# Final sums of half of the tokens by TensorE in PSUM, expert 60 on the first accumulator, and the last routing interleaved with the shared expert

## The diff under test

Three things change. `SERIAL` falls from 4 to 2, so that expert 60 adds into the first accumulator. In the last routing, the steps of the shared expert are set in another order on TensorE, VectorE and ScalarE, and the routing weights of the last two tiles are stored by SyncE's queue in place of ScalarE's. At the end, the chunks 4 to 7 (tiles 8 to 15) are summed in PSUM: TensorE leaves the last two shared outputs there, and adds the residual, the gated first and the gated second accumulator by matmuls with the identity (float32); VectorE only multiplies those chunks by the gate, ScalarE copies the sums out, and SyncE's queue stores all chunks.

```diff
-SERIAL = 4
+SERIAL = 2
+        SUMMED = 8
+        SUM_BANK = dict(zip(range(SUMMED, NT), (2, 4, 3, 5, 6, 7, 0, 1)))
+        ON_PE = range(SUMMED // TPF, NF)
+        ON_DVE = range(SUMMED // TPF)
+        STORE_ORDER = 4, 5, 0, 6, 7, 1, 2, 3
...
# SyncE
+            begin, n = ROUTES[NR - 1]
+            sp.wait_ge(s_wts, NR)
+            sp.dma_start(h2_dram[begin * P:(begin + n) * P, D:D + E].rearrange("(t p) e -> p t e", p=P),
+                         wts[:, 0:n, :]).then_inc(s_wts_out, 16)
...
-            for c in range(NF):
+            for c in (*ON_PE, *ON_DVE):
                 sp.dma_start(acc_b[:, c, :, :], av[1][:, TPF * c:TPF * c + TPF, :]).then_inc(s_acc_b[c], 16)
+            ov = out.rearrange("(t p) n -> p t n", p=P)
+            for c in STORE_ORDER:
+                if c in ON_PE:
+                    sp.wait_ge(s_copied, TPF * (c + 1) - SUMMED)
+                else:
+                    sp.wait_ge(s_fin, c + 1)
+                sp.dma_start(ov[:, TPF * c:TPF * c + TPF, :], xres[:, TPF * c:TPF * c + TPF, :]).then_inc(s_out, 16)
...
# ScalarE
             step(0, 0)
-            store_weights(4)
-            for n in range(1, FRONT - 2):
-                step(n, n % 2)
-                if n <= 2:
-                    for half in range(2):
-                        weigh(13 + n, half)
+            step(1, 1)
+            gates(3, 1)
+            rows_hi(4, 0)
+            for half in range(2):
+                weigh(14, half)
+            hidden_hi(3, 1)
+            for half in range(2):
+                weigh(15, half)
+            step(3, 1)
...
-            ov = out.rearrange("(t p) n -> p t n", p=P)
-            for c in range(NF):
-                act.wait_ge(s_fin, c + 1)
-                act.dma_start(ov[:, TPF * c:TPF * c + TPF, :], xres[:, TPF * c:TPF * c + TPF, :]).then_inc(s_out, 16)
+            for t in range(SUMMED, NT):
+                act.wait_ge(s_sum, t - SUMMED + 1)
+                act.activation(xtile(t), ps[:, SUM_BANK[t], :], ACT.Copy).then_inc(s_copied, 1)
...
# TensorE (down_last is down without its stop, into the banks of SUM_BANK)
             down(1, 1, sh_d_hi[0], sh_d_lo[0])
+            up(3, 1, sh_gu_hi, sh_gu_lo)
+            turn_shared(4)
+            down(2, 0, sh_d_hi[0], sh_d_lo[0])
+            up_first(4, 0, sh_gu_hi, sh_gu_lo)
             pe.wait_ge(s_posr, 5)
-            for n in range(2, FRONT - 2):
-                up(n + 1, 1 - n % 2, sh_gu_hi, sh_gu_lo)
-                place(12 + n)
-                turn_shared(n + 2)
-                down(n, n % 2, sh_d_hi[n // (NSH // B)], sh_d_lo[n // (NSH // B)])
+            place(14)
+            up_second(4, 0, sh_gu_hi, sh_gu_lo)
+            up_third(4, 0, sh_gu_hi, sh_gu_lo)
+            turn_shared(5)
+            place(15)
+            down(3, 1, sh_d_hi[0], sh_d_lo[0])
...
-            for p in range(2):
-                down(LAST + p, p, sh_d_hi[B - 1], sh_d_lo[B - 1])
+            pe.wait_ge(s_ya, LAST)
+            pe.wait_ge(s_yd, LAST)
+            down_last(FRONT, 0)
+            pe.wait_ge(s_xa, LAST + 2)
+            pe.wait_ge(s_xd, LAST + 2)
+            down_last(FRONT + 1, 1)
+
+            def add_to(t, what, start, stop):
+                return pe.matmul(ps[:, SUM_BANK[t], :], ident, what, start=start, stop=stop)
+
+            pe.wait_ge(s_hidden, LAST + 4)
+            for t in range(SUMMED, NT):
+                add_to(t, xtile(t), t < FRONT * HALVES, False)
+            for c in ON_PE:
+                pe.wait_ge(s_gated_a, c - ON_PE[0] + 1)
+                for k in range(TPF):
+                    add_to(TPF * c + k, first_part(c)[:, k, :], False, False)
+            for c in ON_PE:
+                pe.wait_ge(s_gated_b, c - ON_PE[0] + 1)
+                for k in range(TPF):
+                    add_to(TPF * c + k, second_part(c)[:, k, :], False, True).then_inc(s_sum, 1)
...
# VectorE
             shared_out(0, 0)
+            hidden(2, 0)
             for n in range(18, COUNTED):
                 route(4, n)
-            hidden(2, 0)
-            for n in range(COUNTED, ROUTED):
+            rows_lo(3, 1)
+            for n in range(COUNTED, 28):
                 route(4, n)
+            hidden_lo(2, 0)
+            shared_out(1, 1)
+            for n in range(28, ROUTED):
+                route(4, n)
+            hidden(3, 1)
             hot(14, 0)
             hot(14, 1)
-            rows_lo(3, 1)
-            hidden_lo(2, 0)
-            shared_out(1, 1)
-            hidden(3, 1)
+            rows_lo(4, 0)
+            shared_out(2, 2)
             collect(14)
             hot(15, 0)
             hot(15, 1)
-            rows_lo(4, 0)
             hidden_lo(3, 1)
-            shared_out(2, 2)
             hidden(4, 0)
             collect(15)
             finish_slots()
...
             add_gated(1, s_acc_a, first_part(1))
-            add_gated(2, s_acc_a, first_part(2))
             hidden(LAST + 1, 1)
             hidden_lo(LAST + 1, 1)
-            shared_out(FRONT, LAST)
+            for c in ON_PE:
+                gated(c, s_acc_a, first_part(c)).then_inc(s_gated_a, 1)
+            add_gated(2, s_acc_a, first_part(2))
             add_gated(3, s_acc_a, first_part(3))
-            add_gated(4, s_acc_a, first_part(4))
-            shared_out(FRONT + 1, LAST + 1)
-            for c in range(5, NF):
-                add_gated(c, s_acc_a, first_part(c))
-            dve.drain()
-            for c in range(NF):
+            for c in ON_PE:
+                gated(c, s_acc_b, second_part(c)).then_inc(s_gated_b, 1)
+            for c in ON_DVE:
                 add_gated(c, s_acc_b, second_part(c)).then_inc(s_fin, 1)
```

More of the change, by code:

```diff
@@ L300, in build_program @@
         s_fin = sem("s_fin")
+        s_gated_a, s_gated_b, s_sum, s_copied = (sem("s_" + n) for n in ("gated_a", "gated_b", "sum", "copied"))
         s_yfree = sem("s_yfree")
@@ L1337, in down, with down_last @@
                 last.then_inc(s_dn, 1)
+            def down_last(n, p):
+                w_hi, w_lo = sh_d_hi[B - 1], sh_d_lo[B - 1]
+                pe.wait_ge(s_hid, n + E + 1)
+                products = ((hid_hi[p][0:IA, 0, :], w_hi[0:IA, 0, :]), (hid_hi[p][:, 1, :], w_hi[:, 1, :]),
+                            (hid_hi[p][0:IA, 0, :], w_lo[:, :]), (hid_lo[p][0:IA, 0, :], w_hi[0:IA, 0, :]),
+                            (hid_lo[p][:, 1, :], w_hi[:, 1, :]))
+                for h in range(HALVES):
+                    for k, (left, w) in enumerate(products):
+                        last = pe.matmul(ps[:, SUM_BANK[n * HALVES + h], :], left[:, h * P:(h + 1) * P], w, start=(k == 0), stop=False)
+                last.then_inc(s_dn, 1)
             def turn_shared(n):
@@ L1913, in _ @@
             shared_out(3, 3)
+            for p in range(2):
+                dve.wait_ge(s_h2_out[p], 16 * (NT // 2))
             dve.wait_ge(s_wts_out, 16 * NR)
@@ L1934, in expert_step, with gated @@
                 weighted(e, p)
+            def gated(c, arrived, part):
+                dve.wait_ge(arrived[c], 16)
+                return dve.tensor_tensor(part, part, gb[:, c // (NF // B), :].unsqueeze(1).to_broadcast([P, TPF, D]), ALU.mult)
             def add_gated(c, arrived, part):
-                dve.wait_ge(arrived[c], 16)
-                dve.tensor_tensor(part, part, gb[:, c // (NF // B), :].unsqueeze(1).to_broadcast([P, TPF, D]), ALU.mult)
+                gated(c, arrived, part)
                 dve.drain()
```

## The computation

```python
h = _layernorm(x, axis=-1) * (1 + cb) + sb          # 2048 tokens, width 512
logits = h @ router_weight.T                        # 64 experts, in 8 groups
topk_idx, topk_w = ...                              # 8 experts of the best 4 groups
buf = zeros((E, CAP, H)).at[flat_e, p].add(x[rows] * valid[:, None])     # CAP = 256
y = einsum('eci,eih->ech', silu(buf @ w_gate) * (buf @ w_up), w_down)    # inner width 176
moe_out = zeros((n, H)).at[rows].add(y[flat_e, p] * (topk_w * valid)[:, None])
x = x + gb * (moe_out + (silu(h @ sh_gate) * (h @ sh_up)) @ sh_down)
```

## Baseline

| | |
|---|---|
| time, median of 3 runs | 1252.39 us (1251.06 to 1252.50) |
| the profiled execution's own time | 1249.28 us |
| its span in the profile | 1247.4 us |
| TensorE (PE) busy | 1142.9 us, 92% |
| VectorE (DVE) busy | 984.0 us, 79% |
| ScalarE (ACT) busy | 757.8 us, 61% |
| GpSimd (POOL) busy | 496.4 us, 40% |
| chain that ended last, by engine | PE 58%, DVE 16%, POOL 7%, issue 6%, DVEq 5%, DMA 5%, ACT 3% |

### Its profile

One profiled execution on the slowest core, in us unless ns is written; L12 is line 12 of the kernel. 1 busy time (PEld: TensorE's weight loads), 2 busy tenths in 40 slices (PEclk: granted clock), 3 DMA queues, 4 the chain that ended last, 5 costly groups with the idle time before them and its releaser, 6 DMA issues.

```text
span 1247.4 us, 25397 instructions
## 1 busy us (share of the span) xinstructions
PE 1142.9 (92%) x8828; PEld 871.5 (70%) x8828; DVE 984.0 (79%) x1893; ACT 757.8 (61%) x1499; POOL 496.4 (40%) x375
## 2 busy tenths in 40 slices
PE   8989999999998888999898899999999999999970
PEld 4455556555565545555557799999999999999960
DVE  4678786866548888685757698898999999999978
ACT  3456455556665535545653477777787878777720
POOL 1123111121222211111010248888888887788630
PEclk9999999999999989999999899999999999999985
DMA  9470000000000000003004179999999999999977
GB/s 349 171 293 1 1 18 2 9 10 1 14 10 9 10 13 10 1 9 112 22 21 122 44 222 298 296 305 297 299 292 297 300 300 297 297 306 292 310 161 269
DMA packets 77166, 189.93 MB, mean 152 GB/s; under 512 B 11496, under 2 KB 12136, under 8 KB 76832
## 3 DMA queue, kind: packets, MB, share of 16 engines
q1 hardware_dynamic: 44256, 112.01, 25.6%
q0 software_dynamic: 28672, 71.32, 23.9%
q10 hardware_dynamic: 4160, 5.58, 1.3%
HBM read 136.36 MB, written 52.51 MB: 151 GB/s over the span
## 4 chain that ended last, share of the span: by engine, by line
PE 58%; DVE 16%; POOL 7%; issue 6%; DVEq 5%; DMA 5%; ACT 3%; SPq 0%; ACTq 0%; POOLq 0%
PE ps L1296 14%; PE ps L1335 8%; PE ps L1115 7%; POOL acc_dram L704 5%; PE ps L1145 4%; PE ps L1033 4%; PE ps L1100 4%; PE ps L1065 4%; DMA acc_dram<-y,slots 3%; PE ps L1282 3%; DVE nmax L1542 3%; POOL xg L689 3%; PE ps L1085 2%; DVE xres L1941 1%; PE ps L1005 1%
## 5 line engine op out<-in xcount | busy, mean ns | idle before, releaser
L704 POOL DMA_INDIRECT acc_dram<-y,slots x128 | 247.8, 1936 | 77.7 <-issue 48.5
L1542 DVE TENSOR_REDUCE nmax<-ps 128x1 f32<-128x512 f32 (+3 forms) x304 | 191.3, 657 | 90.8 <-PE ps L1069 50.8
L813 ACT ACTIVATE probs<-ps 128x512 f32<-128x512 f32 (+1 forms) x320 | 159.1, 554 | 85.4 <-PE ps L1100 84.3
L655 POOL TENSOR_SCALAR_AFFINE_SELECT probs<-probs 128x512 f32<-128x512 f32 x64 | 44.4, 695 | 378.6 <-ACT probs L813 378.5
L689 POOL DMA_INDIRECT xg<-h_dram,slots x128 | 133.5, 1043 | 90.6 <-DVE slots L1733 46.9
L1065 PE MATMUL ps<-kpad,qpT 128*128 128x512 f32 (+3 forms) x384 | 147.1, 450 | 15.2 <-DVE nmax L1542 13.2
L1296 PE MATMUL ps<-x_hi,e_gu_hi 128*112 128x256 f32 (+1 forms) x768 | 120.1, 278 | 0.0
L1296 PE MATMUL ps<-x_hi,e_gu_lo 128*112 128x256 f32 (+1 forms) x768 | 119.6, 278 | 0.0
L1100 PE MATMUL ps<-qT,kT 98*128 98x512 f32 (+1 forms) x320 | 114.0, 433 | 5.7 <-ACT probs L813 5.5
L1744 DVE TENSOR_TENSOR e_gu_lo<-e_gu,e_gu_hi 128x1408 fp32r<-128x1408 f32 x64 | 103.8, 1623 | 8.3 <-issue 6.8
L1296 PE MATMUL ps<-x_lo,e_gu_hi 128*112 128x256 f32 (+1 forms) x768 | 109.9, 279 | 0.0
(11 more groups left out here) (223 smaller groups left out, 2351.2 us busy)
## 6 DMA issues: line engine op xcount, KB each, us to landing
e_gu<-in_gate_up SPq DMA_DIRECT2D x64, 704.0 KB
e_d<-in_w_down SPq DMA_DIRECT2D x64, 224.0 KB
acc_dram<-h SPq DMA_DIRECT2D x2, 4608.0 KB, 25.9
e_d<-in_w_down SPq DMA_DIRECT2D x64, 128.0 KB
wmod_b<-in_wmod SPq DMA_DIRECT2D x2, 2048.0 KB, 22.2
xg<-h_dram SPq DMA_DIRECT2D x16, 256.0 KB, 5.9
acc_a<-acc_dram SPq DMA_DIRECT2D x8, 512.0 KB, 9.1
acc_b<-acc_dram SPq DMA_DIRECT2D x8, 512.0 KB, 7.5
```

The source lines that it names most:

```text
L704: pool.indirect_dma_start(out=acc_dram[a], out_offset=bass.IndirectOffsetOnAxis(ap=slots[:, at:at + 1], axis=0), in_=y[e % 2][:, h, :], in ...
L813: act.activation(probs[:, n % PROBS, 2 * pr:2 * pr + 2, off:CW], unit_bank(2 * n + pr)[:, :, off:CW], ACT.Exp).then_inc(s_exp, 1)
L1542: dve.tensor_reduce(nmax[:, 1 if lo else 0, first:first + heads], max_view(n, heads, hi - lo), AX.X, ALU.max, negate=True).then_inc(s_max, 1)
```

## Expected

The prediction took TensorE's waits for VectorE to limit the middle, and GpSimd's serial adds, then VectorE's gated sums, the end. Its terms, 4 + 12 = 16 us, gave 1236 us, range 1229 to 1245.

## Timing with the edit

Faster: a run takes 1.0% less time than it did.

The changed kernel takes 1240.10 us (median, 1238.85 to 1242.23) against 1252.45 us for the kernel before: 12.35 us less, a ratio of 0.990 with a 95% interval of 0.9886 to 0.9913. The forecast was 1236 us, within 1229 to 1245.

A forecast was written before the change was run, and what follows sets the result against it.

The forecast's parts named there:

- The middle: Last routing with shared steps between its pieces: slots, first gather and all behind about 4 us earlier, close to both idle stretches.
- The step named beside it: In the last routing, ScalarE no longer waits for the routing weights; the prediction gave this no size of its own.
- The adds: GpSimd's serial adds: with expert 60 on the other accumulator, 61 waits only for its own rows; last add about 5 us earlier.
- The 10.7 us from expert 59 to 60: GpSimd's adds before the change: second start 10.7 us after the first, though the producers' pace is about 7.4 us.
- The sums: VectorE's second-accumulator part at the end: begins about 7.5 us earlier, takes 14.8 instead of 19.6 us, 12 us less.
- TensorE's 24 matmuls: Identity matmuls in the last sums: about 0.86 us each, 21 us from 1206 us, ending just ahead of VectorE.
- the feared fall of the clock: Slower case, 0.03: lower TensorE clock in last sums doubles 21 us to 41, slots delayed 4 us; about 1256 us.
- The sum: Whole kernel: 4 us from the middle plus 12 us at the end, 16 us, giving 1236 us.

## Afterwards

### Why the prediction was right, and which terms were mis-sized

The change made the kernel 12.35 us faster (1252.45 to 1240.10 us), and two things carry it. The shared expert's steps now stand between the pieces of the last routing, which takes 5.5 us off the stretch from the last row statistic ahead of that routing to the first routed rows on TensorE (53.31 to 47.83 us). And the last sums are shared between TensorE and VectorE, which takes 7.9 us off the way from the last add into DRAM to the end (31.8 us before, 23.9 us after). Put alone into the kernel before, the new order measured a ratio of 0.9965 and the sums 0.9958.

- **The middle, forecast 4 us: 5.5 us, in part by another way.** The forecast was that TensorE's idle stretches of 1.82 and 2.42 us would close. They did (0.19 and 0.71 us are left), but with the longer wait for the first gather (1.44 for 0.79 us) TensorE's idle time in this stretch fell by 2.7 us only. The other 2.8 us the forecast had not counted: the lower granted clock went with the waits. The clock's mean over the stretch was 0.94 before and 1.00 after, and the same work took 42.83 us of TensorE in place of 45.60. That 5.5 us lie near 4 is therefore partly luck. The step named beside it, that ScalarE no longer waits for the routing weights, was worth nothing that the medians can show: the kernel before with that alone has a ratio of 0.9996 (0.9986 to 1.0006).

- **The adds, forecast 5 us earlier: mis-sized, 0.7 us.** The forecast let expert 61 start at its rows' pace and kept the lengths of the adds behind it as they had been. It did start so, 6.4 us earlier as counted from the first routed rows. But the first accumulator's eight loads now wait for expert 60's add and run beside the adds of 61 and 62. From start to start these took 10.66 and 10.42 us. With the loads held back they took 7.37 and 7.46 us. So of the 6.4 us 5.7 were lost again inside the chain of adds. The 10.7 us from expert 59 to 60 in the kernel before, which the forecast put down to the shared accumulator, had the same loads beside them (issued from 1176.76 us): the move changed which adds the loads slow, and not what they cost. With expert 60 put back on the second accumulator the kernel took 1239.21 us, the same as the change, and its last add landed 547.6 us behind the last row statistic, against 547.7 us. Alone in the kernel before, the new accumulator was worth 2.4 us, by another way: VectorE no longer waited 2.69 us for an add before it weighted expert 63, and VectorE bounded the end there. In the changed kernel VectorE waits 3.76 us for the first chunk of the second accumulator in any case, so that this gain is not there to be had. The Trainium skill says in "DMA: Bandwidth & Descriptors", section "Issuing engines are not separate DMA queues", that transfers issued by different engines run on the same 16 DMA engines and interleave there. Loads from SyncE's queue would then take time from GpSimd's adds, and the two pairs of distances agree with that.

- **The sums, forecast 12 us with the adds: about 8.6 us.** The forecast was that VectorE's part of the second accumulator would begin 7.5 us earlier and take 14.8 instead of 19.6 us, and that its end sets the kernel's as before. Counted from the first routed rows it began 5.8 us earlier, since it had to wait for the adds, and it took 15.25 us (1218.01 to 1233.26 us), so that VectorE ended 10.1 us earlier. TensorE's 24 matmuls took three times 7.03 us at the upper clock level and ended at 1228 us, ahead of VectorE as forecast (by 5 us); the feared fall of the clock did not come. The last 1.5 us were lost behind VectorE, a term that the forecast left as it was: the last store landed 4.7 us behind VectorE instead of 3.2 us. From 1216 to 1236 us the DMA engines were busy throughout, at 396 GB/s. With four of the eight stores left out it was 3.2 us again, and a store took 2.8 instead of 5.2 us. The loads of the second accumulator and the stores, 8.39 MB, take 21.2 us at that rate, of the 23.9 us from the last add to the end, so the transfers are a second limit close beside VectorE's sums. Without those four stores the kernel's end came 1.9 us earlier behind the last row statistic; how early the transfers would let it come with a faster VectorE, no run shows. The Trainium skill, in the section "Where 436 GB/s comes from" of the same page, gives 435 GB/s as the ceiling on the SBUF side and about 358 GB/s as the limit from memory for such transfers; this run held 396 GB/s for 20 us, so the lower figure did not bind here.

- **The sum.** From the last row statistic ahead of the routing the two profiles differ by 5.5 + 0.7 + 7.9 = 14.1 us, against 16 forecast: 1.5 us more than forecast in the middle made good part of the 3.4 us missing at the end. The other profiles of the two kernels agree: from that row to the end pass 585.7 and 586.1 us before, 571.5 to 572.1 us after. The profiles' spans differ by only 9.4 us, since the changed kernel's was 4.7 us later at that row, in code that is the same in both. The kernel before, profiled twice, had that row at 661.72 and 663.25 us, and the changed kernel, three times, between 664.4 and 666.4 us. The forecast took one profile's front as fixed. The granted clock goes with the difference: TensorE was busy 603.3 us up to that row in the kernel before and 609.7 us in the changed one, for the same work. With only the accumulator of expert 60 changed, far behind that row, it stood at 667.41 us, with TensorE busy 611.4 us. Whether a part belongs to the program all the same stays open. The medians differ by 12.35 us and not by 9.4 because the profiled execution of the kernel before took 1249.28 us, 3.2 us less than the median, and that of the changed kernel 1239.79 us, 0.3 us less.

### What to carry to other kernels

When a serial chain of transfers is shortened by moving one link, look at which other transfers are released by the moved link: here eight loads began later and lay beside the rest of the chain, at 3 us for each add. Before a long link is put down to the chain itself, look at what lay beside it. When an engine's work at the end is cut, put the bytes still to be moved over the rate that the DMA engines reach; here 8.39 MB at 396 GB/s are 21.2 of the last 23.9 us, and the last store landed 1.5 us later than before. Small dependent steps on one engine are best filled with the other stage's steps; here that cut the idle time of the engine behind them by 2.7 us and kept its granted clock at 1.00 in place of 0.94, which was worth as much again.

### What was not expected of the hardware

- An indirect add of 256 rows of 2 KB into DRAM, from its start to that of the one chained behind it, takes 7.4 to 7.5 us with the accumulator loads held back (7.8 us for the last one in the kernel before, 8.1 us with expert 60 put back) and 10.4 to 10.7 us beside them.
- A store of 512 KB lands 2.8 us after its issue when little else is under way and 5.2 us (median) when loads and stores fill the DMA engines.
- The same program reaches the same instruction, about 660 us in, at times 1.5 us apart (661.72 and 663.25 us; the changed kernel 664.4 to 666.4 us), and TensorE's time up to there goes with it: busy for 603.3 us at a mean clock of 0.98 where it came at 661.72 us, and for 611.4 us at 0.96 in a run with the same code up to there, where it came at 667.41 us. Two profiles are best compared from a row just ahead of the change, and not from the start of the span.
